# Two causal attentions inside a whole transformer kernel: loads issued after a head's shift rows, four PSUM banks for second-pass scores and one for the value sums

**Trace summary.** One profiled execution on the slowest core, in us unless ns is written; L12 is line 12 of the kernel. 1 busy time (PEld: TensorE's weight loads), 2 busy tenths in 40 slices (PEclk: granted clock), 3 DMA queues, 4 the chain that ended last, 5 costly groups with the idle time before them and its releaser, 6 DMA issues. The chain is left out here.

```text
span 6716.7 us, 170930 instructions
## 1 busy us (share of the span) xinstructions
PE 5676.3 (85%) x63620; PEld 3316.9 (49%) x63620; DVE 4291.5 (64%) x7318; ACT 2737.4 (41%) x5424; POOL 1259.1 (19%) x681
## 2 busy tenths in 40 slices
PE   7688888888997886988898989888997989678889
PEld 3244444444443553444444444545654555466655
DVE  5677777777884325878787878843254632699832
ACT  1066566666665121566665656651221111000011
POOL 1597700000000012000000000000131100477710
PEclk9799999999998897899999999998998999777789
DMA  6322200000001214100000000013101111000011
GB/s 181 116 66 68 68 18 30 18 29 19 28 8 44 91 53 151 30 18 28 20 26 22 24 24 19 18 32 92 47 16 43 38 49 31 30 19 19 16 40 31
DMA packets 217650, 288.51 MB, mean 43 GB/s; under 512 B 18210, under 2 KB 189220, under 8 KB 208164
## 3 DMA queue, kind: packets, MB, share of 16 engines
q1 hardware_dynamic: 199204, 246.14, 11.7%
q0 software_dynamic: 4064, 25.18, 1.1%
q10 hardware_dynamic: 13600, 6.56, 0.3%
HBM read 183.19 MB, written 94.11 MB: 41 GB/s over the span
## 5 line engine op out<-in xcount | busy, mean ns | idle before, releaser
L397 DVE TENSOR_REDUCE a_piece_max<-a_first_ps 128x1 f32<-128x512 f32 (+3 forms) x4608 | 2686.9, 639 | 825.6 <-PE a_first_ps L265 793.0
L357 ACT ACTIVATE a_exps<-a_second_ps 128x512 f32<-128x512 f32 (+3 forms) x4608 | 2283.0, 565 | 1447.5 <-PE a_second_ps L265 1436.0
L265 PE MATMUL a_first_ps<-a_k_rows,a_q_rows 96*32 96x512 bf16 (+3 forms) x18432 | 1923.5, 378 | 472.6 <-DMA a_q_rows<-a_shift_lo 327.9
L265 PE MATMUL a_second_ps<-a_q_rows,a_k_rows 98*32 98x512 bf16 (+3 forms) x18432 | 1868.1, 369 | 39.0 <-issue 28.2
L305 PE MATMUL a_acc_ps<-a_exps,a_v_cols 128*32 128x512 f32 (+3 forms) x9216 | 1240.0, 570 | 0.4 <-ACT a_exps L357 0.4
L265 PEld LDWEIGHTS a_first_ps<-a_k_rows,a_q_rows 96*32 96x32 bf16 x18432 | 649.1, 97 | 1009.2 <-issue 379.1
L265 PEld LDWEIGHTS a_second_ps<-a_q_rows,a_k_rows 98*32 98x32 bf16 x18432 | 687.2, 97 | 676.4 <-ACT a_exps L357 339.9
L930 POOL MEMSET m_spread<- 16x256 f32 x2 | 0.6, 301 | 3196.7 <-POOLq L2002 3196.7
L1076 PE MATMUL f_up_ps<-f_xt,f_wi 128*128 128x512 f32 x896 | 410.1, 601 | 6.0 <-DMA f_bias_out<-in_L_ffn_down_bias_dram 6.0
L305 PEld LDWEIGHTS a_acc_ps<-a_exps,a_v_cols 128*32 128x32 f32 x9216 | 359.4, 112 | 90.0 <-ACT a_exps L357 9.0
L1087 PE MATMUL f_y_ps<-f_wd,f_act_t 128*128 128x256 f32 x1792 | 392.1, 379 | 0.0
(11 more groups left out here) (216 smaller groups left out, 5562.7 us busy)
## 6 DMA issues: line engine op xcount, KB each, us to landing
v_cols<-p_v_tiles SPq DMA_DIRECT2D x16, 1024.0 KB, 6.8
a_v_cols<-v_cols SPq DMA_DIRECT2D x32, 512.0 KB
f_raw<-x SPq DMA_DIRECT2D x32, 512.0 KB, 4.5
q_parts<-p_parts SPq DMA_DIRECT2D x32, 384.0 KB, 2.7
k_parts<-p_parts SPq DMA_DIRECT2D x32, 384.0 KB, 2.6
a_q_rows<-q_parts SPq DMA_DIRECT2D x32, 384.0 KB
a_k_rows<-k_parts SPq DMA_DIRECT2D x32, 384.0 KB
x<-f_y SPq DMA_DIRECT2D x24, 512.0 KB, 3.2
```

The source lines that it names most:

```text
L265: done = pe.matmul(out[c:c + 32], left[:, c:c + 32], right, start=start, stop=stop, tile_position=(0, c))
L357: nc.scalar.activation(exps[:, t % NE, start:BANK], second_ps[:, t % NS, start:BANK], ACT.Exp, scale=HD ** -0.5).then_inc(exp_ready, 1)
L397: nc.vector.reduce_max(piece_max[:, qt, piece:piece + 1], first_ps[:, slot, 0:width], AX.X).then_inc(first_read, 1)
```

**Timings so far.**

- median of 3 runs: 6718.72 us
- the profiled execution's own time: 6718.48 us
- its span in the trace: 6716.7 us
- TensorE (PE) busy: 5676.3 us, 85% of the span
- VectorE (DVE) busy: 4291.5 us, 64%
- ScalarE (ACT) busy: 2737.4 us, 41%
- GpSimd (POOL) busy: 1259.1 us, 19%
- granted TensorE clock, mean of the span: 0.91

**Computes.**

```
scores = jnp.einsum('bhqd,bhkd->bhqk', Q, K) / jnp.sqrt(jnp.float32(d_k))
causal = jnp.tril(jnp.ones((S, S), dtype=bool))
scores = jnp.where(causal, scores, -jnp.inf)
attn = jax.nn.softmax(scores, axis=-1)
out = jnp.einsum('bhqk,bhkd->bhqd', attn, V)
```

**Patch.** Three things change, all in `attention`.

- SP issues the seven loads of head h + 2 after the shift rows of parts 2, 3 and 4 of head h are stored, and no longer ahead of them.
- `NS` goes from 3 to 4 banks; `acc_ps` goes from two banks to one.
- Since the low and the high group of a slot now share the bank, the low group of slot p is copied out by itself, 32 partitions at a time, in rounds 4, 8, 12 and 16, and the high groups together as before: five copies a head (`READS`) for two. ScalarE does each behind the third exponential of a round, no longer behind the fourth. TensorE waits for the copy at the head of `times_v` in the round that follows the group's end, and in round 0 for the last copy of the head before.

```diff
-    FS, NS, NE = 3, 3, 8
-
-    COPIES = (max(i for i, tiles in enumerate(rounds) if any(t[1] < 4 for t in tiles)), R - 1)
+    FS, NS, NE = 3, 4, 8
+
+    FIRST_END = [4 * p + 3 for p in range(4)]
+    READS = 5
...
-        acc_ps = ps("acc_ps", [P, 2, BANK])
+        acc_ps = ps("acc_ps", [P, BANK])
...
             def store_out(h, s):
-                sp.wait_ge(acc_read, h.at(2, s + 3))
+                sp.wait_ge(acc_read, h.at(READS, 1 + (READS if s else READS - 1)))
...
             def step(h, loads, last):
+                for n in range(ready, len(MAX_PARTS)):
+                    store_shift(h, n)
                 if loads:
                     sp.wait_ge(pv_done, h.at(T, NE))
                     load(h.next(2))
-                for n in range(ready, len(MAX_PARTS)):
-                    store_shift(h, n)
                 store_out(h, 0)
...
             def times_v(h, g):
 
+                if g == 0:
+                    pe.wait_ge(acc_read, h.at(READS, 1))
+                elif g - 1 in FIRST_END:
+                    pe.wait_ge(acc_read, h.at(READS, 2 + FIRST_END.index(g - 1)))
                 for p, (kt, c, start, _) in enumerate(rounds[g]):
-                    if kt == 0 and c in (0, S // BANK - 1):
-                        pe.wait_ge(acc_read, h.at(2, 1 + c // 4))
                     pe.wait_ge(exp_ready, h.at(T, NS + 4 * g + p + 1))
-                    pe.matmul(acc_ps[32 * p:32 * p + VW, c // 4, start:BANK], v_cols[:, h.slot, kt, :],
+                    pe.matmul(acc_ps[32 * p:32 * p + VW, start:BANK], v_cols[:, h.slot, kt, :],
...
-            def exponentials(h, g):
+            def exponentials(h, g, copies=nothing):
                 for t, (_, _, start, _) in enumerate(rounds[g], 4 * g):
...
+                    if t % 4 == 2:
+                        copies()
...
             def step(h, last):
                 for g in range(R):
                     if g + 1 < R:
-                        exponentials(h, g + 1)
+                        exponentials(h, g + 1, lambda: copy_out(h, g))
                     elif not last:
-                        exponentials(h.next(1), 0)
-                    if g in COPIES:
+                        exponentials(h.next(1), 0, lambda: copy_out(h, g))
+                    else:
                         copy_out(h, g)
 
             def copy_out(h, g):
-                s = COPIES.index(g)
-                act.wait_ge(out_stored[s], h.past(4 * DMA, 0))
-                act.wait_ge(pv_done, h.at(T, NE + 4 * g + 4))
-                nc.scalar.copy(out_t[:, s, :], acc_ps[:, s, :]).then_inc(acc_read, 1)
+                if g in FIRST_END:
+                    p = FIRST_END.index(g)
+                    act.wait_ge(out_stored[0], h.past(4 * DMA, 0))
+                    act.wait_ge(pv_done, h.at(T, NE + 4 * g + p + 1))
+                    nc.scalar.copy(out_t[32 * p:32 * p + VW, 0, :], acc_ps[32 * p:32 * p + VW, :]).then_inc(acc_read, 1)
+                elif g == R - 1:
+                    act.wait_ge(out_stored[1], h.past(4 * DMA, 0))
+                    act.wait_ge(pv_done, h.at(T, NE + 4 * g + 4))
+                    nc.scalar.copy(out_t[:, 1, :], acc_ps[:, :]).then_inc(acc_read, 1)
```

More of the change, by code:

```diff
@@ L233, in step @@
                 store_out(h, 1)
-            sp.sem_inc(acc_read, 2)
+            sp.sem_inc(acc_read, 1)
             sp.sem_inc(first_read, FS)
```

**Forecast.** TensorE was taken to bound a head but for waits on shift rows queued behind loads; 6718.5 - 385 (loads) + 0 (new place) + 13 (copies) - 5 (fourth bank) = 6341 us, with 8 in 10 for 6300 to 6390.

**Outcome.** The kernel now needs 5.3% less time.

The changed kernel takes 6364.05 us, the median of 4 runs (6357.7 to 6370.63), beside 6718.28 of the kernel before on the same chip: ratio 0.9469 [0.9453, 0.9486], 354 us less. The forecast was 6341, so 23 us of the forecast saving of 377 are missing. The profiled execution took 6357.7 us (span 6356.0, granted clock 0.93).

A forecast was written before the change was run, and what follows sets the result against it.

The forecast's parts named there:

- Loads behind the shift rows, −385: Heads 1 to 13 of both attentions: PE's wait for shift rows held up by the loads goes, saving 385 us.
- the clock term: TensorE after each shift-row wait: 2.4 us lost to a lowered clock, 27 times, 65 us that come back.
- The loads' new place, 0: SP's queue, rounds 13 to 24: the loads hold it 30 us with nothing behind them due earlier, cost 0.
- Copies by group, +13: ScalarE ahead of the fourth exponential: 128 group copies at 0.1 us each, +13 us, ends 0 and +63.
- The fourth bank, −5: Scores in PSUM: fewer weight-load waits for ScalarE, taken as 5 us gained, ends 0 and -55.
- Waits of the value products for the copies, below 15 us in all: TensorE at the head of `times_v`: a sign of being right, waits for copies under 15 us together.
- Heads of 97 to 102 us: Heads 1 to 13: a sign of being right, near 97 to 102 us each, longer behind a loop return.
- 1 (the fourth bank gives much): Score weight loads waiting for ScalarE, 339.9 us, are on the path: at most 6291 us; chance 0.05.
- 2 (the loads collide): Loads in their new place cost PE 1 to 4 us in each of 28 heads: 6370 to 6455; chance 0.07.
- 3 (the clock does not hold): TensorE's clock still drops between groups of scores, so 65 us don't come back: 6406 us; chance 0.02.
- 4 (slower by the single bank): Late copies from the one bank of value sums make PE stand at `times_v`: 6720 to 6760 us; chance 0.02.
- 5: Shift rows 2 come late for another reason, such as output pieces ahead of them: about 6720; chance 0.01.

The follow-up runs named there:

- loads_mid: The kernel before, with the loads issued between shift rows 2 and shift rows 3 and nothing else changed: 6631.62 us, ratio 0.9874.
- three_banks: The changed kernel with three banks for scores instead of four, all else as changed: 6359.71 us, ratio 0.9473.
- loads_alone: The kernel before, with only the loads moved behind shift rows 2 to 4; banks and copies as before: 6337.3 us, ratio 0.944.
- loads_last: The kernel before, with the loads moved behind shift rows 1 of the next head: 6501.45 us, ratio 0.9679.

**Why the prediction came out as it did.**

Direction and mechanism were right, and 6364 lies in the range of 6300 to 6390; the size was 23 us off. By the steps:

- **Loads behind the shift rows, −385: right.** Measured alone, −377. The wait of PE for `a_shift_lo` is gone, the clock came back, and the clock term was confirmed by loads_mid. The part that stays at loop returns was put at 69 us and is 76; that is nearly all that is missing here.
- **The loads' new place, 0: right.** The ordinary head with a load takes 96.94 us, without one 96.91. VectorE's waits for code are 23.4 us in 8 cases, 2.9 each beside the 2.7 of before, and not doubled.
- **Copies by group, +13: too small.** They cost about 20 us (three_banks against loads_alone, 22 between medians of one chip). The step that failed is the sentence "nearest 0.1": read from round 4 alone, where 0.10 is what the trace shows again, and multiplied by all 128 copies. A head pays 0.18 a copy on average, and 0.48 in round 16. The upper bound rested on ScalarE's instructions starting 0.49 us apart; in rounds 8, 12 and 16 they don't, and the fourth exponential is 0.73 us late. That the mean lies within the bounds of 0 and 0.49 is in part luck: round 12 pays only 0.12, and other rounds win some back.
- **The fourth bank, −5: nothing seen.** Three banks give the same time within the interval; a gain of 5 us could not be told from none.
- **Waits of the value products for the copies, below 15 us in all: right.** They are 1.3 us of the matmuls and 2.3 of their weight loads. But the prediction also named waits for the fourth exponential of some tenths as a sign of being wrong, and they came: the weight loads of the value products waited 51.8 us for exponentials in all. With three banks, at the same time, it is 12.1 us, so most of it was not the copies' cost. What remains is 0.3 to 0.4 us in round 16 of nearly every head, in both kernels, and that is the dear copy.
- **Heads of 97 to 102 us: partly.** 97.65 ordinary, 102.81 behind a return in the second attention; in the first such a head took 106.62, with PE standing for code (4.1 and 2.4 us) and a clock of 0.97.

−377 for the loads, +22 for the copies and 0 for the bank make −355; measured −354. That the sum closes to 1 us is chance, since each interval is some 10 us wide either way.

The rivals: 1 (the fourth bank gives much) fell with three_banks. 2 (the loads collide) is not so where the change puts them, and real in two other places. 3 (the clock does not hold) fell: the clock is 1.00 in an ordinary head with three banks and with four, 0.99 over heads 1 to 13. The Trainium skill, TensorE: Matmul & The Clock Gate, section "A second HAM failure mode: psum-queue depth-cycling", tells of another kernel whose clock kept changing because of short idles between groups of matmuls. This kernel, which also cycles through its banks, does not behave so: the heads shown with a lower clock are those in which PE stood for microseconds, for shift rows or for code. 4 (slower by the single bank) would need 2.4 us a copy; a head pays 0.18, and doubled copies 0.37 more each. 5 is refuted by the missing wait.

**What to carry to other kernels.**

A small transfer that an engine waits for shouldn't be issued on a queue behind large ones whose data are needed much later; count what a queue holds from the first issue to the first late landing (29 to 30 us here), and look where in the loop that stretch hurts no one, small pieces behind it included. Read the worth of a wait from the length of the stage, not from its sum: a 328 us wait of the matmuls was worth 377 with its clock, and 245 us of weight-load waits were worth nothing. And when a cost per instance is read from one instance, look at the others before it is multiplied by 128: here the copy in round 4 cost 0.10 us and the one in round 16 0.48.

**What had not been expected of the hardware.**

- The issuing engine stands too, whatever the reason. Four small output DMAs behind the seven loads took SP 15.01 us to issue (11.46 with the loads last), against 1.05 us for three of them with no load ahead (at 2800 us in loads_mid).
- Small pieces behind large ones are not free on the queue: in loads_last they held it for the 5 us between the loads' 29 and PE's release at 34.2, at 15 GB/s.
- A hardware loop's return is dear here. The eight returns inside heads 1 to 13 cost 76 us, 9.5 each, of which PE's and VectorE's own waits for code are only 60; written out, the same program was 94 to 100 us faster.
- A copy of 32 partitions takes as long as one of 128: medians of 577 and 581 ns. And ScalarE starts a copy of partitions 0 to 31 while the exponential ahead of it still runs (0.49 us behind its start), but one that begins at partition 32, 64 or 96 only when it has ended (0.62), and holds the next exponential for 0.60 or 0.61 us.
